# Decoder layer on one core: the shared expert in 64-row halves or in one block, with a new order of work

**Trace summary.** The page is one execution under the profiler, slowest core; times in us unless marked ns, Lnnn a source line. Parts: engine busy times, 40 slices in busy tenths (PEclk is TensorE's granted clock), DMA queues, the critical chain, the costliest instruction groups (busy, mean ns, idle before and its releaser), DMA issues.

```text
span 274.2 us, 4990 instructions
## 1 busy us (share of the span) xinstructions
PE 251.1 (92%) x1503; PEld 135.7 (49%) x1503; DVE 240.4 (88%) x535; ACT 232.5 (85%) x397; POOL 74.9 (27%) x139
## 2 busy tenths in 40 slices
PE   4999999997898998999999999899999798998892
PEld 3434453442253464454535673454557263775582
DVE  7399999999999999999999999999997977478553
ACT  4698998989999999999999998889973797775561
POOL 7735036220510333836600224034200034000000
PEclk9999999999999999999999999999999999997568
DMA  5899800000000000000000000000001000101001
GB/s 165 246 282 209 138 4 0 10 13 11 6 2 4 14 13 11 5 11 10 11 11 0 4 0 4 11 8 1 16 8 39 1 2 0 42 0 41 0 1 38
DMA packets 19066, 9.53 MB, mean 35 GB/s; under 512 B 2841, under 2 KB 19040, under 8 KB 19040
## 3 DMA queue, kind: packets, MB, share of 16 engines
q1 hardware_dynamic: 18978, 9.20, 14.6%
q10 hardware_dynamic: 62, 0.02, 0.0%
HBM read 7.11 MB, written 1.05 MB: 30 GB/s over the span
## 4 chain that ended last, share of the span: by engine, by line
PE 49%; ACT 23%; DVE 15%; issue 10%; DMA 1%; DVEq 0%; ACTq 0%
PE bank L617 16%; PE bank L808 6%; PE bank L687 4%; PE bank L701 4%; PE bank L636 4%; DVE h_buf L1709 3%; PE bank L675 3%; PE bank L754 2%; PE bank L796 2%; DVE q_buf L1727 2%; ACT q_buf L1200 2%; ACT probT L1213 2%; DVE smax L1745 2%; DVE h_buf L1734 2%; ACT r L1268 2%
## 5 line engine op out<-in xcount | busy, mean ns | idle before, releaser
L617 PE MATMUL bank<-xT,waiv_sb 128*128 128x512 f32 x192 | 95.4, 616 | 3.5 <-ACT iv_buf L1184 1.8
L361 POOL TENSOR_SCALAR a_buf<-a_buf 128x512 f32<-128x512 f32 x32 | 29.7, 929 | 94.8 <-ACT a_buf L1175 93.5
L617 PEld LDWEIGHTS bank<-xT,waiv_sb 128*128 128x128 f32 x192 | 33.3, 193 | 38.5 <-issue 27.8
L1709 DVE TENSOR_TENSOR_SCAN h_buf<-a_buf,restart 128x520 f32<-128x520 f32 x32 | 40.7, 1273 | 4.1 <-POOL a_buf L361 4.1
L1734 DVE TENSOR_TENSOR_SCAN h_buf<-a_buf,q_buf 128x520 f32<-128x520 f32 x32 | 39.7, 1241 | 0.0
L636 PE MATMUL bank<-h_buf,wmix_sb 128*128 128x512 f32 x64 | 33.2, 611 | 0.9 <-DVE h_buf L1734 0.9
L1745 DVE TENSOR_REDUCE smax<-bank 128x8 f32<-128x512 f32 x32 | 21.7, 681 | 3.4 <-PE bank L675 3.3
L701 PEld LDWEIGHTS bank<-v,probT 128*64 128x64 f32 x512 | 17.3, 137 | 12.7 <-issue 10.1
L1175 ACT ACTIVATE a_buf<-bank,vec 128x512 f32<-128x512 f32 x32 | 21.4, 688 | 2.6 <-PE bank L617 2.3
L1727 DVE SCALAR_TENSOR_TENSOR q_buf<-h_buf,q_buf 128x520 f32<-128x520 f32 x32 | 22.4, 703 | 0.0
L1718 DVE SCALAR_TENSOR_TENSOR q_buf<-q_buf,iv_buf 128x512 f32<-128x512 f32 x32 | 21.9, 688 | 0.4 <-ACT q_buf L1200 0.4
(11 more groups left out here) (220 smaller groups left out, 416.6 us busy)
## 6 DMA issues: line engine op xcount, KB each, us to landing
ctx_key<-in_ctx_dram SPq DMA_DIRECT2D x2, 1024.0 KB, 12.4
kexp<-cT SPq DMA_DIRECT2D x128, 8.0 KB
waiv_sb<-in_L_attn_W_aiv_dram SPq DMA_DIRECT2D x3, 384.0 KB, 6.2
x_nat<-in_x_dram SPq DMA_DIRECT2D x4, 256.0 KB, 6.8
ctx_nat<-in_ctx_dram SPq DMA_DIRECT2D x4, 256.0 KB, 3.8
out_dram<-r SPq DMA_DIRECT2D x3, 256.0 KB, 3.2
wmix_sb<-in_L_attn_W_mix_dram SPq DMA_DIRECT2D x1, 512.0 KB, 6.0
w_sb<-in_L_ffn_rW_dram SPq DMA_DIRECT2D x2, 256.0 KB
```

Of the source, the lines that this page charges most:

```text
L361: nc.gpsimd.tensor_scalar(seqs(a_buf, ct), seqs(a_buf, ct), 1.0, TINY, ALU.min, ALU.max).then_inc(a_clamped, 1)
L617: nc.tensor.matmul(held(what, g * CT + ct)[:, :], waiv_sb[:, part, ct * P:(ct + 1) * P], xT[:, g * TOK:(g + 1) * TOK], start=True, stop=Tr ...
L1709: nc.vector.tensor_tensor_scan(h_buf[:, ct, :], a_buf[:, ct, :], restart[:, :], 0.0, ALU.mult, ALU.add).then_inc(g_made, 1)
```

**Starting point.**

| what | value |
|---|---|
| time, median of 3 runs | 275.03 us (274.82 to 275.30) |
| the profiled execution's own time | 276.04 us |
| its span, first to last instruction | 274.2 us |
| TensorE (PE) busy | 251.1 us, 92% |
| VectorE (DVE) busy | 240.4 us, 88% |
| ScalarE (ACT) busy | 232.5 us, 85% |
| GpSimd (POOL) busy | 74.9 us, 27% |
| mean granted TensorE clock | 0.971 |
| chain that ended last | PE 49%, ACT 23%, DVE 15%, issue 10% |

**Computes.**

```python
x = layernorm(x + recurrence(x))             # a, i, v = split(x @ W_aiv); a gated scan over 64 tokens; @ W_mix
x = layernorm(x + cross_attention(x, ctx))   # 16 heads of 8, 64 keys, mask; @ Wp.T + bp
x = layernorm(x + experts(x))

def experts(X):
    shared = silu(X @ sW1 + sb1) @ sW2 + sb2               # 128 -> 64 -> 128
    logits = X @ routing_W.T + expert_bias                 # 8 experts
    activation = sqrt(softplus(logits))
    top_vals, top_idx = top_k(activation, 2)
    cf = sum(one_hot(top_idx) * top_vals)
    hdn = silu(X @ rW1[e] + rb1[e])                        # every expert, 128 -> 64
    return shared + sum_e cf[e] * (hdn[e] @ rW2[e] + rb2[e])
```

**Change tried.** The shared expert's first product becomes one matmul of 64 hidden rows and all columns of the chunk, its SiLU one instruction on 64 partitions, and its second product reads rows 0 to 63 for every tile in one block. One copy of s_w2 and of s_b1 is loaded in place of two. The lists of blocks of all engines and BANKS are written anew; the warm-up transposes at the head of TensorE's list go, and one such block stands among the last values blocks. The new branch for ASIDE is not taken, since ASIDE is empty.

```diff
-            for half in range(2):
-                sp.dma_start(w2_sb[half * HID:(half + 1) * HID, MT, :], s_w2).then_inc(w_in, 16)
+            sp.dma_start(w2_sb[0:HID, MT, :], s_w2).then_inc(w_in, 16)
...
             def hidden(c, m, after=None):
+                width = P if m < MT else HID
...
-                if m < MT:
-                    nc.tensor.matmul(to[:, 0:CHUNKS[c][1] * P], w1_sb[:, m * P:(m + 1) * P], x2T[:, cols(c)], ...)
-                else:
-                    wide = CHUNKS[c][1] * P // 2
-                    for half in range(2):
-                        last = nc.tensor.matmul(to[half * HID:(half + 1) * HID, 0:wide], w1_sb[:, MT * P:MT * P + HID],
-                                                x2T[:, cols(c)][:, half * wide:(half + 1) * wide], ...)
+                nc.tensor.matmul(held("hidden", c * (MT + 1) + m)[0:width, 0:CHUNKS[c][1] * P], w1_sb[:, m * P:m * P + width],
+                                 x2T[:, cols(c)], start=True, stop=True).then_inc(hid_ready, 1)
...
             def experts_out(c, part, after=None):
-                def shared(side): # half of the tiles, rows side * 64 to side * 64 + 63; side 0 in part 1, side 1 in part 2
+                for t in range(CHUNKS[c][1]):
...
+                    elif part == 1:
+                        lhsT, rhs = tile(hs[0:HID, MT, cols(c)], t), w2_sb[0:HID, MT, :]
...
             def silu(c, m):
-                wide = CHUNKS[c][1] * P // (1 if m < MT else 2)
+                width = P if m < MT else HID
-                nc.scalar.activation(hs[:, m, cols(c)][:, 0:wide], held("hidden", c * (MT + 1) + m)[:, 0:wide], ...)
+                nc.scalar.activation(hs[0:width, m, cols(c)], held("hidden", c * (MT + 1) + m)[0:width, 0:CHUNKS[c][1] * P], ...)
...
             # head of TensorE's list
             prep(0)
-            warm_up(0, 7)
             project_i(0, 0)
             prep(1)
             project_a(0, 0)
...
             # end of ScalarE's list
-            route_sqrt(3)
             table("silu_and_others")
             silu(3, 0)
             x2_copied(4)
             silu(3, 1)
             silu(3, 2)
+            table("natural_log_exp_and_others")
+            route_sqrt(3)
+            route_exp(4)
+            table("silu_and_others")
             silu(3, 3)
+            silu(3, 4)
             combine_copied(3)
-            silu(3, 4)
+            silu(4, 0)
             table("natural_log_exp_and_others")
-            route_exp(4)
             route_ln(4)
             route_sqrt(4)
             table("silu_and_others")
-            silu(4, 0)
             silu(4, 1)
+            silu(4, 2)
             combine_copied(4)
-            silu(4, 2)
             silu(4, 3)
             silu(4, 4)
             table("natural_log_exp_and_others")
```

More of the change, by code:

```diff
@@ L201, in decoder_layer @@
         BANKS = {
[L202 to L219, removed]
+            "prep": "1317344001207",
+            "za": "27500323236271764170775627234352",
+            "zi": "71241075765631417732474174613237",
+            "zv": "75610761202575022673756147067444",
+            "mix": "4406",
+            "turned": "2420",
+            "x1": "2175",
+            "scores": "75316515323105146521352753027140",
+            "probs": "63773613236721350113202353334724",
+            "values": "6021332601742606",
+            "attn": "04560",
+            "out": "40673",
+            "x2": "37670",
+            "logits": "74620",
+            "hidden": "1637751203572023754203620",
+            "cf": "50375",
+            "spread": "66112032314257173430",
+            "y": "51541",
         }
@@ L226, in decoder_layer @@
         LATE = (3, 4)
+        ASIDE = ()
+        aside_to = lambda n: sum(k <= n for k in ASIDE)
         e, u, dlt, dg, rc = rt[1], rt[2], rt[4], rt[5], rt[6]
@@ L790, in experts_out @@
                     pe.wait_ge(hw_made, c * MT + part - 1)
-                wide, half = CHUNKS[c][1], CHUNKS[c][1] // 2
-                def shared(side):
[L794 to L812, removed]
+                for t in range(CHUNKS[c][1]):
+                    if part == 0:
+                        lhsT, rhs = tile(cfT[:, cols(c)], t), b2_bf[:, :]
+                    elif part == 1:
+                        lhsT, rhs = tile(hs[0:HID, MT, cols(c)], t), w2_sb[0:HID, MT, :]
+                    else:
+                        lhsT, rhs = tile(hw[:, part - 2, cols(c)], t), w2_sb[:, part - 2, :]
+                    last = nc.tensor.matmul(tile(held("y", c), t), lhsT, rhs, start=(part == 0 and t == 0),
+                                            stop=(part == MT + 1), skip_group_check=True)
                 last.then_inc(part_done, 1)
             prep(0)
-            warm_up(0, 7)
             project_i(0, 0)
@@ L830, in _ @@
[L830 to L841, removed]
@@ L853, in _ @@
-            prep(8, after=(a_made, 9))
+            project_i(0, 1, after=(prep_copied, 1))
+            project_v(0, 0, after=(a_made, 2))
+            project_i(0, 2, after=(a_made, 1))
+            project_v(0, 1, after=(a_made, 3))
+            prep(2, after=(i_made, 2))
+            project_v(0, 2)
+            project_a(0, 4, after=(a_made, 4))
+            project_i(0, 3)
+            project_a(0, 5, after=(prep_copied, 2))
+            project_a(0, 6, after=(i_made, 3))
+            prep(3, after=(iv_made, 1))
@@ new lines, in _ @@
+            project_i(0, 4, after=(prep_copied, 3))
+            prep(4, after=(a_made, 6))
+            prep(5, after=(i_made, 4))
+            project_i(0, 5, after=(a_made, 5))
+            project_i(0, 6, after=(prep_copied, 4))
+            project_v(0, 3, after=(i_made, 5))
+            project_v(0, 4, after=(i_made, 6))
+            project_v(0, 5, after=(i_made, 7))
+            prep(6, after=(prep_copied, 6))
+            prep(7, after=(iv_made, 5))
+            project_v(0, 6, after=(iv_made, 3))
@@ L890, in _ @@
-            scores(0, 1, after=(a_made, 17), second=(iv_made, 14))
+            project_a(1, 2, after=(i_made, 10))
+            project_v(1, 0, after=(a_made, 9))
+            prep(9, after=(iv_made, 8))
+            project_i(1, 2, after=(i_made, 8))
+            project_i(1, 3, after=(a_made, 11))
+            mix(0, 3)
+            project_a(1, 3, after=(iv_made, 9))
+            project_v(1, 1, after=(prep_copied, 9))
+            mix(0, 4)
+            project_a(1, 4, after=(i_made, 9))
+            mix(0, 5)
@@ new lines, in _ @@
+            mix(0, 6)
+            project_a(1, 5, after=(prep_copied, 10))
+            project_v(1, 2, after=(a_made, 12))
+            prep(10, after=(iv_made, 11))
+            mix(0, 7)
+            project_i(1, 4, after=(a_made, 10))
+            project_i(1, 5, after=(a_made, 14))
+            project_a(1, 6, after=(a_made, 13))
+            turn_mix(0, after=(prep_copied, 11))
+            project_a(1, 7, after=(i_made, 12))
+            project_v(1, 3, after=(i_made, 11))
+            project_i(1, 6, after=(mixT_made, 1))
@@ new lines, in _ @@
+            values(0, 7)
+            project_a(2, 7, after=(prob_copied, 6))
+            turn_attn(0, after=(attn_made, 2))
+            prep(12, after=(i_made, 22))
+            project_i(2, 6, after=(i_made, 21))
+            project_i(2, 7, after=(attn_made, 4))
+            project_v(2, 4, after=(prep_copied, 13))
+            out_proj(0, after=(i_made, 23))
+            project_v(2, 5, after=(a_made, 23))
+            scores(1, 1, after=(shifted, 9), second=(i_made, 24))
+            project_v(2, 6, after=(a_made, 24))
@@ new lines, in _ @@
+            scores(1, 2, after=(attnT_made, 1), second=(iv_made, 22))
+            project_i(3, 0, after=(iv_made, 21))
+            turn_x2(0, after=(shifted, 11))
+            turn_probs(1, 0, after=(shifted, 10))
+            project_i(3, 1, after=(res_made[2], 1))
+            turn_probs(1, 1, after=(x2T_made, 1))
+            logits(0, after=(i_made, 25))
+            project_a(3, 0, after=(prob_copied, 9))
+            values(1, 0, after=(prob_copied, 10))
+            project_v(2, 7, after=(shifted, 12))
@@ new lines, in _ @@
+            values(1, 1)
+            project_i(3, 2, after=(iv_made, 23))
+            project_a(3, 1, after=(lg_made, 1))
+            project_v(3, 0, after=(i_made, 26))
+            project_a(3, 2, after=(a_made, 25))
+            project_a(3, 3, after=(attn_made, 5))
+            mix(2, 0, after=(shifted, 13))
+            mix(2, 1)
+            project_i(3, 3, after=(iv_made, 24))
+            turn_probs(1, 2, after=(i_made, 27))
+            mix(2, 2)
+            turn_probs(1, 3, after=(a_made, 26))
@@ new lines, in _ @@
+            mix(2, 3)
+            scores(1, 3, after=(i_made, 28), second=(iv_made, 25))
+            mix(2, 4)
+            values(1, 2, after=(a_made, 28))
+            values(1, 3)
+            turn_probs(1, 4, after=(a_made, 27))
+            hidden(0, 0, after=(shifted, 15))
+            hidden(0, 1, after=(prob_copied, 11))
```

(244 more changed lines are left out.)

925 lines of the change are left out of this document (375 added, 550 removed).

**Effect.** Change in run time: -1.7%.

| | before | after |
|---|---|---|
| median of 20 runs each | 275.14 us (272.52 to 277.06) | 271.60 us (269.02 to 274.56) |
| ratio of the two | | 0.9832 (95% interval 0.9802 to 0.9862) |
| the profiled execution's own time | 276.04 us | 269.14 us |
| its span | 274.2 us | 267.3 us |

The kernel became 1.3% faster by the medians of all runs (3.5 us) and 1.7% by the ratio. The ratio leaves out the slowest runs as disturbed, six of the 20 after, while the medians count all. The two profiled executions differ by 6.9 us: both kernels spread over 4 to 6 us from run to run, in the main with the granted clock of TensorE, and the profile after fell among its best runs, that before among its slower ones.

What follows compares the result with a forecast made beforehand. The prediction took TensorE's matrix work to set the time. Its sum was 275.0 - 1.4 (freed ScalarE time) + 0.5 (extra table switch) + 0.1 (shared SiLU) = 274.2 us, range 270.8 to 277.6.

Steps and rivals of the forecast that it cites:

- The matrix work bounds the kernel, and a new order can only win back gaps: Whole kernel: TensorE nearly always busy (54.22 of 60 us in the middle), so reordering only wins back gaps or shortens the tail.
- The shared expert is worth next to nothing: Shared block: same column count, TensorE gains nothing sure; wider SiLU adds 0.9 us of ScalarE, mostly hidden, charged 0.1 us.
- A third of the freed ScalarE time reaches the end: 1.4 us: ScalarE's list: four table loads fewer save 5.1 us, about 4.2 us net; a third, 1.4 us, reaches the end.
- The extra switch of tables in the last stretch costs 0.5 us: Last 18.20 us: one more table switch and back, 2.6 us of ScalarE, busy only 7.68 us there; charged 0.5 us.
- The prediction's strongest rival: Last chunk's routing: extra loads land whole on its chain, gaps opened equal gaps closed, 277.2 us; slower by over 0.2%: 0.37.
- The warm-up blocks at the head are worth nothing: Head of TensorE's list: the warm-up transposes leave it, for about nothing.

**Why the prediction had the direction right and the size wrong.**

The main cause of the gain is the new order of the blocks in the body, which is all up to the last values block (the attention's last product with the values; the rest is the end): there the kernel is 5.25 us shorter (241.05 against 246.30 us) at the same granted clock, with 1.98 us less idle time of TensorE and 3.27 us less busy time for nearly the same matmuls. In three other traces with the new body at full clock it took 240.70 to 241.00 us, and with the old lists for the end behind it the kernel kept the gain (270.25 us against 274.98 of the kernel before beside it). The prediction was 274.2 us, a gain of 0.8 us; the medians gave 3.5 us. The time lies inside the predicted range, but the gain is over four times the one forecast.

**The matrix work bounds the kernel, and a new order can only win back gaps.** Right for the most part: TensorE is busy 92% of the span before and 91% after. But it is not the only bound: in the new order six table loads more on ScalarE, and no matrix work, made the kernel 5.7 us slower by the medians.

**The shared expert is worth next to nothing.** Right, and shown from both sides: with the halves put back in the new order the kernel took 269.96 us, and with the one block put alone into the old order 274.53 us, against 275.00 us of the kernel before beside it. One reason in it was wrong. The prediction said that TensorE gains nothing, because the columns are the same. In fact two halves that write to different 64 partitions overlap: the shared block's first product took 0.65 us for a chunk of four tiles in halves and 1.07 us in one block. The second product went the other way, 6.2 us busy in all with the halves in the new order and 4.9 us with the one block, and the first product in all 2.9 and 4.5 us, so the two nearly cancel. The Trainium skill, page "TensorEngine Tiling (Array Packing)", section "Tiling Modes", says that different tiles can execute matmuls in parallel; the trace agrees for the first product, with 0.65 against 1.07 us.

**A third of the freed ScalarE time reaches the end: 1.4 us.** This is the step that failed. It priced the reordering by one thing alone, the four table loads that ScalarE has fewer, and gave every other effect of the new order no term in the sum. The body gained 5.25 us, nearly four times the term. The loads were also counted net, as four fewer; by stretch they are six fewer in the body and two more in the end. But the loads alone are not the missing gain either. Taking six loads (7.7 us) from the old order gave 1.25 us to TensorE, at the one place where it waited for ScalarE right behind a load, and the time of the whole did not fall clear of noise: 274.57 us, ratio to the kernel before 1.0004 (0.9955 to 1.0053), at a somewhat lower clock. Adding six loads to the new order cost about 5.5 of 7.7 us in the body, and 277.29 us in all. So ScalarE's time was worth 16% in one order and some 70% in the other, at the places tried. Our reading, not tested further, is that the old order has other waits in line behind each load and the new one has used up the room, so that the gain is that of the lists fitted together and the fewer loads are a part of the fit. Which engine's list does it was not taken apart, since the banks and the waits on them tie the lists to one another.

**The extra switch of tables in the last stretch costs 0.5 us.** No run bears this out, and its sign hangs on the lists around it. With this switch taken out of ScalarE's list alone the kernel took 274.71 us, 3.1 us above the median after, with the end at 29.65 us in place of 26.25 us and its clock at 0.80 in place of 0.91. The two loads are on the chain that ends last, but they let the last routing begin while TensorE still has matmuls; how much of the difference is the clock was not separated. With all lists of the old end on the new body, which also lack the switch, the kernel took 270.25 us, no slower than with the new end. The prediction's strongest rival, in which these loads land whole on the last chunk's chain for 2.6 us, did not come about either.

**The warm-up blocks at the head are worth nothing.** In line with the traces: the first projection starts at 5.43 us before and at 5.57 us after. It was not tried alone.

What stays open is how much of the 5.25 us is given back in the end at equal clock. The best runs of both kernels, at mean clocks of 0.99, differ by 272.3 - 269.0 = 3.3 us, and there is no trace of such a run of the kernel before. An estimate: the best run of the kernel before spans 270.5 us, so if its body took 246.3 us as in the trace, its end took 24.2 us. Behind the new body the end took 26.25 us, and with the old end's lists 26.00 us, so some 2 of the 5.25 us would be given back; why was not tested.

**What to carry over.**

The price of an engine's time is not a property of the instruction but of the order around it: six table loads (7.7 us of ScalarE) freed 1.25 us when taken from one order and cost about 5.5 us when added to another. When all lists are laid out anew, a count of what became fewer gives the direction at best; follow a landmark through both traces and see where the lead arises, and look behind the landmark for what is given back. A switch of tables that starts a long serial chain earlier can be worth more than it costs, in one set of lists and not in the next.

**What was not expected of the hardware.**

The granted clock moves the time as much as the change did. Over the 20 runs of the kernel after, the mean clock lay between 0.964 and 0.991 and the time between 274.56 and 269.02 us, in the main the shorter the higher the clock. One execution of the very program of the kernel after (the run with the doubled loads, which did not come into it) lost clock in the middle of its body:

```profile
140.00:150.00 10.00, 10.00 (x81) 5.83 (x78) 9.81 (x16) 9.39 (x14) 3.36 (x6) 1.00 0.06 11
150.00:160.00 10.00, 9.41 (x63) 5.25 (x61) 7.96 (x14) 7.78 (x11) 0.61 (x1) 0.83 0.01 3
...
154.00:155.00 1.00, 0.41 (x4) 0.41 (x4) 0.96 (x4) 1.00 (x3) 0.00 (x0) 1.00 0.00 0
155.00:156.00 1.00, 1.00 (x8) 0.78 (x7) 1.00 (x3) 0.98 (x3) 0.00 (x0) 0.76 0.00 0
156.00:157.00 1.00, 1.00 (x2) 0.48 (x3) 0.78 (x1) 0.93 (x1) 0.00 (x0) 0.50 0.00 0
```

TensorE had been busy all the time, then idled 0.59 us, and the clock fell right behind that to 0.50, the lower of its two levels (1.2 and 2.4 GHz). The profiled execution of the kernel after was busy as long in these stretches, with the same idle time, and kept its clock:

```profile
140.00:150.00 10.00, 10.00 (x67) 5.16 (x65) 9.81 (x16) 9.69 (x14) 2.58 (x5) 1.00 0.06 12
150.00:160.00 10.00, 9.41 (x77) 6.26 (x76) 9.31 (x21) 9.38 (x14) 1.23 (x2) 1.00 0.01 2
```

So neither the load nor the idle time alone tells when the clock falls. The body with the lost clock ended at 243.65 us in place of 241.05, of which 0.94 us was there before the fall.

Matmuls of 128 x 512 in the first microseconds took up to 1,223 ns each against 592 ns at the median, although the rows give a granted clock of 1.00 there. How long this lasts differs between executions: the same 14 projection matmuls from 10.17 us took 6.25 us in the kernel after and 8.11 us in the run with six loads more, which is where that run became 1.87 us late.

A table load took 1,283 ns in all runs, and the next activation began right behind it (load at 60.45 us, activation at 61.74 us in the kernel before). The Trainium skill, page "ScalarE: Activation LUTs", section "What ACT_TABLE_LOAD costs", gives about 1,283 ns for the load, which agrees, and about 1,380 ns of drain on top for every switch, which this case does not show.
